# Two-layer graph network on one core: in layer one TensorE fetches a fourth tile per three turns, and ScalarE's row shares change

## The diff under test

In turns with `p == 1` of the first layer the last tile of group 0 is also found by TensorE and no longer gathered by GpSimd. Its compare stands in stage 2 of the turn before (after the products), its find at the head of stage 3, its copy in ScalarE's stage 3. Both found tiles share one set of compared blocks and one place in PSUM. In stages with a find ScalarE issues its row transfers ahead of the copy and the SiLU; in the others behind them, as before. Its rows in the stages of a turn are 8, 20, 8, 8 (10, 20, 10, 0 in the last turn of a tile) in place of 12, 12, 12, 12 (12, 12, 8, 0). The second layer keeps its shares.

```diff
-MORE_AT = ((), (0,1,2))
-PICK_ROWS = ((2,), (0, 1, 2))
+MORE_AT = ((1,), (0, 1, 2))
+PICK_ROWS = ((0, 2), (0, 1, 2))
...
-SHARES = ((12,) * 8 + (12, 12, 8, 0),) * 2
+SHARES = ((8, 20, 8, 8) * 2 + (10, 20, 10, 0), (12,) * 8 + (12, 12, 8, 0))
...
+            def more_next(p):
+
+                return own_weights and p >= -1 and (p + 1) % PERIOD in more_at
...
                 def stage(f, it, o, s, p, e, k):
+                    finds = own_weights and (o == 1 or (o == UNROLL - 1 and more_next(p)))
+                    if finds:
+                        row_part(f, it, o, s, p, e, k)
...
                             if fetched(p, s, 2):
-                                put(f, p, e, 2, 0, 0, s == 1)
+                                put(f, p, e, 2, picks_of(p).index(2), 0, s == 1)
                             else:
                                 act.sem_inc(found_copied, 1)
+                        if o == UNROLL - 1 and more_next(p):
+                            put(f, p, e, 0, 0, 1, False)
...
-                    row_part(f, it, o, s, p, e, k)
+                    if not finds:
+                        row_part(f, it, o, s, p, e, k)
...
                                 products(f, it, o, 1, s, p, e)
+                            if o == UNROLL - 2 and more_next(p):
+                                compare(f, p, e, 0, 0, 1, False)
...
-                                    compare(f, p, e, 2, 0, 1, False)
+                                    compare(f, p, e, 2, 1 if more_next(p) else 0, 1, False)
...
+                    if own_weights and o == UNROLL - 2 and more_next(p):
+                        pe.wait_ge(found_copied, pick_number(f, p, e, 0, 1) + 1)
...
                     if own_weights and not first:
-                        pe.wait_ge(turn_done, UNROLL * f - 1)
+                        pe.wait_ge(turn_done, UNROLL * f + (1 if nxt else -1))
...
-                        last = nc.tensor.matmul(found_at[:, i, 0:D], match[layer][i][:, t, :], H[:, t, :],
+                        last = nc.tensor.matmul(found_at[:, 0 if own_weights else i, 0:D], match[layer][0 if own_weights else i][:, t, :], H[:, t, :],
...
                         if fetched(p, s, 2):
-                            find(f, p, e, 0, 0, s == 1)
+                            find(f, p, e, picks_of(p).index(2), 0, s == 1)
                         else:
                             pe.sem_inc(found, 1)
+                    elif o == UNROLL - 1 and more_next(p):
+                        find(f, p, e, 0, 1)
```

More of the change, by code:

```diff
@@ L874, in put @@
                             act.wait_ge(agg_done, UNROLL * f + free)
-                    nc.scalar.activation(g[:, slot(-1, u, TILES - 1), :], found_at[:, i, 0:D], ACT.Copy).then_inc(found_copied, 1)
+                    nc.scalar.activation(g[:, slot(-1, u, TILES - 1), :], found_at[:, 0 if own_weights else i, 0:D],
+                                         ACT.Copy).then_inc(found_copied, 1)
                 def row_part(f, it, o, s, p, e, k):
@@ L953, in compare @@
                     wide = [P, NT, P]
-                    nc.vector.tensor_tensor(match[layer][i], wanted.unsqueeze(1).to_broadcast(wide),
+                    nc.vector.tensor_tensor(match[layer][0 if own_weights else i], wanted.unsqueeze(1).to_broadcast(wide),
                                             node_id_sb[:].unsqueeze(2).to_broadcast(wide),
@@ L1101, in aggregate @@
                     if own_weights and o == 0 and fetched(p, s, 2):
-                        pe.wait_ge(found_copied, f + 1)
+                        pe.wait_ge(found_copied, pick_number(f, p, e, picks_of(p).index(2)) + 1)
+                    if own_weights and o == UNROLL - 2 and more_next(p):
+                        pe.wait_ge(found_copied, pick_number(f, p, e, 0, 1) + 1)
                     if o % UNROLL == 1 and (s is None or s >= UNROLL):
```

## The computation

```python
h_s = s @ lin1_ws * a * _inv(S_IN)
h_v = jnp.einsum('nci,cd->ndi', v, lin1_wv) * a[:, :, None] * _inv(V_IN)
hid = jax.nn.silu(edge_scalars @ fc_w1 * _inv(R))
w = hid @ fc_w2 * _inv(FC_HID)
w1, w2, w3, w4, w5 = jnp.split(w, [64, 128, 160, 192], axis=-1)
es = h_s[edge_src]
ev = h_v[edge_src]
m_s1 = w1 * es * e0
m_s2 = w4 * jnp.einsum('eci,ei->ec', ev, e1) * _inv(3)
m_v1 = (w2 * es)[:, :, None] * e1[:, None, :]
m_v2 = w3[:, :, None] * ev * e0[:, :, None]
m_v3 = w5[:, :, None] * jnp.cross(ev, e1[:, None, :]) * _inv(2)
agg_s = jax.ops.segment_sum(mid_s, edge_dst, num_segments=n) * inv_nn
agg_v = jax.ops.segment_sum(mid_v, edge_dst, num_segments=n) * inv_nn
...
x = x + _L0_gnn_ref(h, node_vec1, src, dst, edge_attr_4, edge_attr_64, ...)
h = jnp.maximum(_layernorm(x, axis=-1), 0.0)
x = x + _L1_gnn_ref(h, edge_attr_4, ..., edge_index)
```

## Baseline

| | |
|---|---|
| median of three runs | 1925.56 us |
| the profiled execution, its time | 1923.73 us |
| its span | 1921.9 us |
| PE busy | 1769.4 us (92%) |
| DVE busy | 1376.1 us (72%) |
| GpSimd (POOL) busy | 1400.7 us (73%) |
| ScalarE (ACT) busy | 178.8 us (9%) |
| chain that ended last | PE 50%, POOL 22%, issue 12%, ACTq 7% |
| granted TensorE clock, mean | 0.97 |

### Its profile

How to read it: one execution, slowest core, us unless ns; L and a number is a source line. 1 busy time by engine, 2 the same in 40 slices (tenths; PEclk the granted TensorE clock), 3 DMA queues, 4 the chain that set the end, 5 groups by cost and what they waited for, 6 DMA issues and landing times.

```text
span 1921.9 us, 58996 instructions
## 1 busy us (share of the span) xinstructions
PE 1769.4 (92%) x16922; PEld 1551.5 (81%) x16922; DVE 1376.1 (72%) x2837; ACT 178.8 (9%) x413; POOL 1400.7 (73%) x1498
## 2 busy tenths in 40 slices
PE   7989888899889889899975899999999999999998
PEld 6567666676767676677755899999999999999998
DVE  6788787878888888878887566656666665666654
ACT  5110010100000001010132000000000000000000
POOL 4577777777777777777765777777777777777774
PEclk8999999999999999999987999999999999999999
DMA  6443343434434343434423333333233333333333
GB/s 226 130 116 104 101 110 95 110 100 104 106 105 106 104 107 103 107 93 116 102 81 94 76 74 77 73 76 76 73 76 74 76 73 77 75 75 76 75 75 92
DMA packets 113339, 181.97 MB, mean 95 GB/s; under 512 B 31272, under 2 KB 80720, under 8 KB 112848
## 3 DMA queue, kind: packets, MB, share of 16 engines
q0 software_dynamic: 70272, 120.03, 25.9%
q1 hardware_dynamic: 35592, 55.14, 9.3%
q10 hardware_dynamic: 7112, 2.94, 0.7%
HBM read 170.94 MB, written 7.05 MB: 93 GB/s over the span
## 4 chain that ended last, share of the span: by engine, by line
PE 50%; POOL 22%; issue 12%; ACTq 7%; DVE 4%; DMA 2%; ACT 2%; DVEq 0%; POOLq 0%; SPq 0%
POOL g L832 21%; PE w_ps L1138 15%; PE sums L1138 9%; ACTq L724 6%; PE sums L1123 6%; PE w_ps L1091 6%; PE sums L1127 5%; PE sums L1148 4%; PE hid_ps L1077 4%; DVE work L988 1%; DMA g<-node_table 1%; ACT work L858 1%; ACTq L721 1%; DMA g<-node_table,src 1%; DVE work L982 1%
## 5 line engine op out<-in xcount | busy, mean ns | idle before, releaser
L832 POOL DMA_INDIRECT g<-node_table,src x1453 | 1375.2, 946 | 469.3 <-issue 433.6
L1138 PE MATMUL w_ps<-H,work 128*128 128x160 f32 x2900 | 403.5, 299 | 1.5 <-issue 1.5
L1138 PEld LDWEIGHTS w_ps<-H,work 128*128 128x128 f32 x2900 | 397.0, 190 | 1.7 <-issue 1.7
L988 DVE TENSOR_TENSOR work<-w_ps,g 128x384 f32<-128x384 f32 (+3 forms) x693 | 298.7, 459 | 52.7 <-PE w_ps L1091 34.0
L1091 PE MATMUL w_ps<-fc_sb,work 64*128 64x224 f32 x1612 | 220.6, 379 | 95.7 <-ACT work L858 54.6
L1007 DVE STREAM_TRANSPOSE turned<-sums 128x160 f32<-128x160 f32 x232 | 79.8, 344 | 319.1 <-PE sums L1148 219.4
L1123 PEld LDWEIGHTS sums<-work,sel 128*32 128x32 f32 x6448 | 198.0, 111 | 108.3 <-issue 66.6
L1091 PEld LDWEIGHTS w_ps<-fc_sb,work 64*128 64x128 f32 x1612 | 170.4, 192 | 129.4 <-DVE work L982 69.3
L936 DVE TENSOR_TENSOR sel<-mixed,sh 128x896 f32<-128x896 f32 x232 | 251.7, 1085 | 26.5
L1123 PE MATMUL sums<-work,sel 128*32 128x160 f32 x6448 | 245.8, 303 | 0.6 <-DVE work L982 0.6
L1127 PE MATMUL sums<-g,sel 128*128 128x160 f32 x1612 | 236.5, 300 | 9.8 <-DMA g<-node_table,src 9.8
(11 more groups left out here) (103 smaller groups left out, 709.8 us busy)
## 6 DMA issues: line engine op xcount, KB each, us to landing
g<-node_table SPq DMA_DIRECT2D x2304, 0.6 KB
g<-node_table ACTq DMA_DIRECT2D x2304, 0.6 KB
feat<-edge_feat_dram SPq DMA_DIRECT2D x60, 512.0 KB
g<-node_table,src POOLq DMA_INDIRECT x1453
named<-src_rows_dram SPq DMA_DIRECT2D x30, 192.0 KB
X<-x_dram SPq DMA_DIRECT2D x5, 400.0 KB, 6.2
named<-src_rows_dram SPq DMA_DIRECT2D x30, 64.0 KB
sh<-edge_sh_dram SPq DMA_DIRECT2D x1, 1624.0 KB
```

Source lines behind the costliest of these rows:

```text
L832: nc.gpsimd.indirect_dma_start(out=g[:, slot(p, u, j), :], out_offset=None, in_=table[layer], in_offset=bass.IndirectOffsetOnAxis(ap=src[: ...
L988: nc.vector.tensor_tensor(blocks(at), w[:, :, 2 * S_CH + j * V_CH:2 * S_CH + (j + 1) * V_CH].unsqueeze(2).to_broadcast([P, n, m, V_CH]), r ...
L1138: last = nc.tensor.matmul(found_at[:, i, 0:D], match[layer][i][:, t, :], H[:, t, :], start=(t == 0), stop=(t == NT - 1))
```

## On the chip

Change in run time: +13.8%.

The changed kernel takes 2194.86 us against 1925.38 us: 269.5 us more, a ratio of 1.1382 (95% interval 1.136 to 1.1404). The forecast was 1930 us, 1913 to 1948.

A forecast was written before the change was run, and what follows sets the result against it. GpSimd's gathers were taken to bound the first layer, 98.3 us a period; the chain gave 3 x 31.7 - 5.5 + 7.0 + 3.5 = 100.1 at worst, likely +0.5, nine times +4.5 on 1925.6: about 1930 us, range 1913 to 1948.

The forecast's parts named there:

- 5.5 us a period gained: TensorE in the first layer: its waits for SiLU, 17.0 us in 300, 1.8 us a turn, would go.
- The new shares take ScalarE's row issues off the path: ScalarE, first layer: the 12 row transfers between lin2 copy and SiLU would no longer delay TensorE, 5.5 us a period.
- 7.0 us for the find: TensorE, first layer: 25 wide matmuls added per period for the new tile, 7.0 us.
- 3.5 for waiting for its compare: Ahead of the new find: VectorE, still in group 2's products, ends the compare some 3.5 us after TensorE is ready.
- three turns of 31.7 us: First layer's chain: one turn read as 31.7 us (432.19 to 463.85), taken three times as the period's base.
- 98.3 us, the period by GpSimd's gathers: GpSimd, first layer: 26 1/3 gathers a turn at 1.245 us, 32.8 us a turn, 98.3 us a period of three.
- The 11.2 us of gathers: GpSimd, first layer: nine gathers fewer at 1.245 us save 11.2 us if the others can follow; all gained gives 1914 us.
- the others follow close behind: First layer: TensorE busy 181 of 200 us and VectorE 163 of 200, close behind GpSimd.

## Looking back

### Why the prediction was wrong

**The main cause: ScalarE's new shares, which put 20 rows into one stage and so 28 or 30 row transfers in one piece ahead of a copy that TensorE waits for.** ScalarE goes through its work in the order of the code: in the turn read, TensorE's find had ended at 438.88 us, but ScalarE began to copy the found row block only at 448.82, right behind the last of 30 row transfers. Such a piece took 13.2 to 13.7 us with 28 rows and 17.3 with the 30 of every third turn. TensorE is through with what it has in the meantime (sums, find, weights, hidden values) about 11 us after the SiLU ahead of the piece, and then may not begin the sums of group 0 until the copy has been made. It rested there 131.5 us in the layer, in 27 turns (3.2 to 3.8 us behind 28 rows, 7.7 or 7.8 behind 30), and ran the matmuls behind the rest at half clock: in 24 of the 27 turns 56 of them took 3.96 us in place of 2.11.

ScalarE's part had two halves, the shares and the order of rows and copy, and four kernels with the fourth tile part them. With the old shares the kernel took 2039.8 us with the rows behind the copy and 2029.4 with them ahead; with the new shares 2159.7 and 2194.9. So the new order did no harm while the shares were the old ones (24 rows in that place), and the new shares cost 120 us in the old order and 165 in the new. With the rows behind the copy, the 20 rows of one stage held up a SiLU in its stead: TensorE waited 138.7 us for it, up to 9.5 us at a time. With the new order and 24 rows in that place as 4 + 20, the kernel took 2061.3 us. With ScalarE's part alone, without the fourth tile, it took 2083.7 us, 159.7 over before.

The prediction took the opposite from this part, 5.5 us a period gained because TensorE would no longer wait for the SiLU; it was 17.7 us a period lost (159.7 / 9). The wait for the SiLU did go away (54.6 us in the layer before, 1.5 after), and the forecast looked no further. The step that failed is "The new shares take ScalarE's row issues off the path": they moved from one path of TensorE's to another. The wait for the copy is in the code of both kernels. The found block lies in the second half of the PSUM buffer that the sums of group 0 are written to (`found_at` is `sums[:, 0:1, 256:512]`), which is presumably why the code lets TensorE wait for the copy ahead of those sums, a stage before VectorE needs the rows for the products of group 2. What would happen without it no run here tried. By the Trainium skill, page "PSUM — Partial Sum Buffer", section "PSUM bank collisions raise a hardware error ⚠️", TensorE and ScalarE must not access one bank in the same partitions at once; no run here shows that.

**The second cause: the fourth tile itself, +115.8 us alone (2039.8 us).** The forecast named both costs and sized them a little low: 7.0 us for the find and 3.5 for waiting for its compare, 10.5 us a period, against 12.9 measured. The find was 7.05 us at full clock. The wait for the compare was 4.76 us, not 3.5, and the find behind this rest ran at a lower clock and took 8.5 to 9.9 us (granted clock 0.76 where it took 9.2, and 1.00 in a find without a rest ahead of it). With the compare one stage earlier the kernel took 1972.2 us: 67.6 us, 7.5 per period, hung on where it stands. No run takes the 46 us apart that stay over before. Nine finds are 63 us (9 x 7.05), in a layer whose TensorE had been idle for 9.5% of the stretch read, and nine compares are 31 us of VectorE (9 x 3.49).

**A base that was too short.** The sum of the forecast set these costs on three turns of 31.7 us, 95.1 us, and compared with 98.3 us, the period by GpSimd's gathers. 31.7 us was one turn. ScalarE's copies behind lin2 (the layer's last product) mark the three turns of a period before:

```profile
432.19 0.38 ACT L864 ACTIVATE lin_sb<-sums 96x256 f32<-96x256 f32 x1 [3.28 <-PE sums L1148]
463.85 0.38 ACT L864 ACTIVATE lin_sb<-sums 96x256 f32<-96x256 f32 x1 [3.28 <-PE sums L1148]
496.13 0.38 ACT L864 ACTIVATE lin_sb<-sums 96x256 f32<-96x256 f32 x1 [3.28 <-PE sums L1148]
530.80 0.38 ACT L864 ACTIVATE lin_sb<-sums 96x256 f32<-96x256 f32 x1 [3.28 <-PE sums L1148]
```

They are 31.7, 32.3 and 34.7 us, together 98.6. The 3.2 us a period that the sum had free for the new tile were not there; that the forecast of 1930 us lay near the time before came of this gap and of the gain of 5.5 us that did not come.

**The 11.2 us of gathers were never to be had.** That GpSimd never rested before was read rightly, and also that the others follow close behind. But the two bounds were nearly equal: as soon as TensorE's turn grew, GpSimd waited for VectorE, 275.5 us in the layer after against 16.9 before. Taking 1.2 us a period off an engine and laying 7.0 on one whose idle time in the loop came in pieces of at most 3.5 us gained nothing even in the best of the kernels tried (1972.2 us).

**What the two parts share.** They add: 115.8 + 159.7 = 275.5 us, against 269.5 for both. The range of the forecast held neither the wait for the copy nor a change of TensorE's clock. Of the 276.0 us that the span grew by, 129.5 are idle time of TensorE, 63.5 the nine finds, and most of the remaining 83 the same matmuls at a lower clock (48.7 us for the sums, 17.2 for lin2 and 14.3 for the finds).

### What to carry to other kernels

When work is moved on an in-order queue, list every operation behind its new place and ask who waits for each: here the SiLU was freed (54.6 us of waits before, 1.5 after) and the copy held up (131.5 us). Count the time between the event that starts the batch and the moment its follower is wanted (here about 11 us), and keep the batch under it; past that line the time was paid on TensorE here, and again in its clock. Long batches hurt on either side of the copy (2159.7 and 2194.9 us), so spread them evenly before moving them. A result that another engine needs at the head of the next stage is better started a whole stage earlier: here that move alone was worth 67.6 us. And where a loop has a period of several turns, take the base of a sum from the whole period.

### What the runs showed that was not expected

The step was steep. 24 rows ahead of the copy in two batches: 2029.4 us, a wait of 30.5 us in the layer, sums at 302 ns a matmul (300 to 900 us). 28 rows (30 in every third turn) in three batches: 2194.9 us, 131.5 us, 346 ns. A piece of 24 rows took 10.6 to 11.1 us, one of 28 took 13.2 to 13.7 and one of 30 took 17.3, so about 4 us of issuing were added a turn on average; the turn grew by 5.7 us (165.5 / 29).

A load of node numbers into ScalarE's registers is not cheap: median 0.94 us in the changed kernel (300 to 600 us) and 0.96 in the one before. In the changed kernel two of the three loads of each turn with 30 rows took 2.9 and 2.0 us, while with 24 rows in every turn none took more than 1.3; what makes them slow no run shows. Twelve rows in one batch took 4.6 to 5.1 us, without the load ahead of them.

A rest of 1.97 us ahead of the weights already slowed them in places (2.08 us for 14 matmuls in place of 1.78) and in others, of 1.96 us, not (1.77), with the fourth tile alone. With 24 rows as 4 + 20, the 56 sums took 2.11 us behind each of the rests of 1.5 to 1.7 us, 3.1 to 3.8 behind each of those of 2.0 to 2.7, and either behind those of 1.8 and 1.9. In the changed kernel all 27 rests ahead of the sums (3.2 us and more) were followed by slow matmuls.
